# A Mamba-style mixer and a top-1 expert layer: earlier first weights, paired small products, order row by transfers, last tiles singly

## Chip, cores and metric

One Trainium2 chip, eight NeuronCores in two dies of four (cores 0 to 3 and 4 to 7). The same program runs on all eight, with no exchange between them. The metric is the device time of the slowest core, in microseconds.

## What is computed

The input is x of shape (2, 8192, 1024). Cut to what matters:

```python
# mixer
u  = layernorm(x)                         # per token
xs, z = split(u @ W_in.T)                 # 2 x 2048 channels
xc = silu(causal_conv4(xs) + conv_b)      # depthwise, over tokens
dt = xc @ W_x[:32].T                      # 32 values per token
a  = softplus(dt @ W_dt.T + b_dt)         # 2048 channels
m  = (xc * a * silu(z)) @ W_out.T + u
x  = x + layernorm(m)
# expert layer
v  = layernorm(x)
e  = argmax(v @ W_router)                 # one of 4 experts per token
h  = gelu(v @ W1[e] + b1[e])              # 4096 values per token
y  = layernorm_affine(h @ Wo + bo + v)
x  = x + layernorm(y)
```

## The kernel before

Each core takes 2048 tokens (16 tiles of 128) and three tokens ahead of them for the convolution. Products are in bf16 and accumulate in PSUM. The engines' programs are written out by hand, one function each (`sp`, `pool`, `pe`, `dve`, `act`), and synchronised by named semaphores; nothing plans the order but the order of the lines.

*First products.* For each half of 1024 tokens a loop runs over 16 groups of 128 channels, 32 steps `gs` in all. Step `gs` multiplies the channels of xs and of z (`mix_group`, L607). ScalarE copies xs, VectorE convolves (`dve_conv`), ScalarE applies silu, VectorE multiplies by silu(z). Two steps later `pe_xp` (L640) adds this group's part of dt: two matmuls of 32 columns of weights over 512 tokens each, into PSUM banks 4 and 5, both at partitions 0 to 31. After each half `dve_dt` (L978) copies the two banks into the tile dt of 32 partitions. `pe_dt` (L651) multiplies dt by a 32x128 block of W_dt, 64 units `u` of 128 channels by 512 tokens. Units always come in twos, one after the other, into two banks. Units 0 to 19 run in batches within the steps 19 to 30, the others in the tile loop. ScalarE makes softplus of them, two at a time, and VectorE multiplies (`dve_ya`).

*Tile loop.* For each of 16 tiles: out-projection (`pe_outproj`, L669), statistics on VectorE, the small root on POOL, the residual, which SyncE stores to DRAM (x2_tok), the second layer norm, stored too (ln2_tok), transposes, logits, and the rank of each token within its expert. Before this loop POOL loads the expert weights 4 to 6 (`load_w1`), into three buffers wq.

*Handover.* VectorE computes the tables that assign token chunks to experts (`dve_tables`). SyncE loads beta behind the tile loop's last stores. POOL issues the loads of weights 0 to 3 (wa) once the out-projection is finished, then gathers 19 chunks of 128 tokens from ln2_tok (L420). TensorE transposes each chunk (`pe_win_transpose`, L745) and VectorE copies it to xsT (L901), so the tokens stand by expert in 11 windows. `pe_first_row` (L749) does the first two groups of 128 hidden channels from wa, window by window, while VectorE already copies the chosen expert's piece of weights 4 to wc (`dve_weights`, L1088).

*Expert stage.* Groups g = 4 to 63: a pair of groups makes one hidden row m = g // 2. For each of 11 windows VectorE copies 512 columns of weights from wq to wc, TensorE does four matmuls (`pe_expert`, L774), and after the second group ScalarE applies gelu into h (`act_gelu`). One load of 512 KB is needed per group, a load may start when the group three before is copied, and VectorE copies one group ahead of TensorE. In the first even groups `pe_order` (L724) makes the order row, which says which token stands at each sorted place: rounds 0 to 4 multiply selectors with the inverse permutation, ScalarE copies each piece into `row` on one partition (`act_order`, L1301). Round 5, ahead of group 14, turns the row into a column with 16 products of one column each:

```python
else:
    for i in range(NT):
        ins = t.matmul(PS[6][:, i:i + 1], T["row"][0:1, 128 * i:128 * (i + 1)], T["negh"][0:1, 0:1],
                       start=True, stop=True)
    ins.then_inc(S["oc_pe"], 1)
```

VectorE scales it into idxc after its copies of group 16. The tile `row` lies where the rows 19 and up of h are written.

*Last product and end.* h @ Wo: tiles 0 to 7 in two halves of 512 output columns with weights in six buffers (L562), tiles 8 to 11 (L576) and 12 to 15 (L587) with weights that POOL loads into the finished part of h. Bank j takes tile j, or column half b. The expert windows s and s + 7 share a bank, so bank 0 is free only after the gelu of window 7:

```python
s = min(j, 6)
t.wait_ge(S["g_act"], NWIN * 31 + (s + 8 if s < 4 else s + 1))
```

POOL gathers v (`init_y`, L478) and x2 by idxc and scatters the result to y_out (L463). VectorE adds bo (L1128), evacuates the banks and sums (`dve_evac`, L1135). Then one loop over f works on three tiles at once: the mean of tile f (L938), the two passes with gamma and beta of tile f - 1 (L945, L946), the last pass of tile f - 2 (L955). ScalarE makes the two roots of each tile (`final_rstd`, L1247: Square with a sum L1250, Ln L1252, Exp L1254) and the second scaling (L1266). In this loop tiles 8 to 11 are evacuated at f = 7, and tiles 12 to 15 at f = 12 to 15.

Of the kernel before, what the change touches and what calls it, by code (L numbers as in the profile page):

```python
# [37 lines left out]
def pack_weights(inp):  # L38
# [6 lines left out]
    d["w_x_t"] = C(f["L0_attn_W_x"][:32].T.reshape(16, 128, 32).transpose(1, 0, 2))  # L45
    d["w_dt_t"] = C(f["L0_attn_W_dt"].T.reshape(32, 2048))
# [32 lines left out]
    "w_x_t": [128, 16, 32], "w_dt_t": [32, 2048], "b_dt_p": [128, 16], "w_out_t": [128, 16, 1024],  # L79
# [11 lines left out]
    "lg_pe", "oh_ve", "rk_pe", "pos_ve", "inv_pe", "inv_ve", "ix_pe", "or_pe", "or_act", "oc_pe", "ord_ve",  # L91
# [12 lines left out]
def hrow(m):  # L104


    if m == 0:
        return 0
    return 31 * TOK + WIN if m == 1 else (m - 1) * TOK


def hslot(s):
    return s * TOK if s < 31 else 31 * TOK + WIN
# [5 lines left out]
def build():  # L119
    nc = bacc.Bacc("TRN2", target_bir_lowering=False)  # L120
    dr = {k: nc.dram_tensor(k, s, F32, kind="ExternalInput").ap() for k, s in DRAM_IN.items()}
    y_out = nc.dram_tensor("y_out", [TOK, D], F32, kind="ExternalOutput").ap()
    ln2_tok = nc.dram_tensor("ln2_tok", [TOK, D], BF16).ap()
# [8 lines left out]
    for name, shape, dt, n in (  # L132
            ("id_bf", [128, 128], BF16, 256), ("up_bf", [128, 128], BF16, 256),
            ("one_bf", [128, 128], BF16, 256), ("conv_w", [128, 64], F32, 256),
            ("conv_b", [128, 16], F32, 64), ("b_dt", [128, 16], F32, 64),
            ("wx", [128, 512], BF16, 1024), ("wrt", [128, 32], BF16, 64), ("b1", [128, 128], F32, 512),
# [20 lines left out]
    sb("b1w", [128, NWIN * 32], F32, offs["conv_w"])  # L157
    assert offs["wrt"] - offs["conv_w"] >= NWIN * 128
# [5 lines left out]
    sb("wdt", [32, 2048], BF16, R4)  # L164
# [107 lines left out]

    def tp_bank(i):

        return PB[6] if i < 12 else PB[4 + i % 2]
# [9 lines left out]
    with contextlib.ExitStack() as es:  # L285
# [22 lines left out]
        def sp(s):  # L308
# [13 lines left out]
            for t in range(NT):  # L322
# [23 lines left out]
        def pool(g):  # L346
# [29 lines left out]
            for i in range(9):  # L376
# [5 lines left out]
                if i == 7:  # L382
                    g.dma_start(out=T["wx"][:].rearrange("p (k f) -> p k f", f=32),
                                in_=dr["w_x_t"][:]).then_inc(S["smallw"], 16)
# [17 lines left out]
            for n in range(4, 7):  # L402
# [9 lines left out]
            for n in range(4):  # L412
                g.dma_start(out=wa[n][:], in_=dr["w1_t"][n]).then_inc(WA[n], 16)
# [18 lines left out]
            g.wait_ge(S["ord_ve"], 1)  # L432
# [910 lines left out]
```

## Time and profile before

| what | value |
|---|---|
| time, median of 3 runs | 1040.6 us (1039.74 to 1042.42) |
| time of the profiled execution | 1040.47 us |
| its span on core 3, the slowest | 1038.7 us |
| span of the fastest core | 1015.7 us |
| TensorE matmuls busy | 940.4 us (91%) |
| VectorE busy | 614.3 us (59%) |
| ScalarE busy | 501.3 us (48%) |
| POOL busy | 223.1 us (21%) |

The span runs from the first to the last instruction of a core; the time has 1.8 us more around it. A busy TensorE is not TensorE at its peak, as matmuls are pipelined and their ends are modelled. In the chain of waits each piece is either work on an engine, the time of a transfer, or "issue", a time in which nothing that the profile shows was waited for; "another core or an unknown queue" is a release for which the profile finds no source.

### The profile page before, as it was taken

How to read it: one execution, taken by the hardware profiler on the slowest of the kernel's cores; microseconds unless marked ns; L12 is line 12 of the kernel's file. 1: busy time of each engine (PE TensorE's matmuls, PEld its weight loads, DVE VectorE, ACT ScalarE, POOL GpSimd, SP SyncE). 2: the span in 40 equal slices, each digit the busy share in tenths (PEclk: the TensorE clock that was granted, in tenths of full speed). 3: DMA queues.
4: the chain of work that ended last, by engine and by line, in shares of the span. 5: the costliest groups of instructions: out<-in, count | busy, mean ns of one | idle time of the engine just before them, and what ended most of it. 6: DMA issues, size and time to landing. Idle time of an engine off the chain costs nothing.

```text
span 1038.7 us, 18474 instructions; the slowest of 8 cores (1015.7 to 1038.7 us)
## 1 busy us (share of the span) xinstructions
PE 940.4 (91%) x6405; PEld 549.2 (53%) x6405; DVE 614.3 (59%) x1683; ACT 501.3 (48%) x942; POOL 223.1 (21%) x385
## 2 busy tenths in 40 slices
PE   2799999899999999932999999999999999999991
PEld 1344444334334445522888888888886444444440
DVE  4598677578766888781544555555552320256963
ACT  4465444477776764220355455555554000064863
POOL 4232211111102222226001111111114111134531
PEclk9899999899999999965899999999999999999996
DMA  9666556465524445867067577777778968987551
GB/s 229 154 136 140 73 71 111 71 103 82 91 36 128 125 129 160 136 131 214 12 102 120 86 123 123 118 115 118 123 121 142 272 88 119 171 196 251 182 196 68
DMA packets 51938, 134.14 MB, mean 129 GB/s; under 512 B 5923, under 2 KB 14371, under 8 KB 51846
## 3 DMA queue, kind: packets, MB, share of 16 engines
q0 software_dynamic: 41472, 101.84, 53.6%
q1 hardware_dynamic: 10374, 31.12, 10.7%
q8 instruction: 52, 0.85, 0.3%
q14 instruction: 40, 0.33, 0.1%
HBM read 179.44 MB, written 20.98 MB: 193 GB/s over the span
## 4 chain that ended last, share of the span: by engine, by line
PE 84%; DVE 7%; issue 3%; another core or an unknown queue 2%; ACT 2%; DMA 1%; POOL 1%; DVEq 0%; SPq 0%; ACTq 0%; POOLq 0%
PE ps L774 23%; PE ps L607 21%; PE ps L562 11%; PE ps L669 10%; PE ps L587 5%; PE ps L576 5%; PE ps L759 2%; DVE wc L1096 2%; PE ps L660 2%; PE ps L646 1%; DVE acc L975 1%; DMA x<-x_loc 1%; PE ps L745 1%; PE ps L690 1%
## 5 line engine op out<-in xcount | busy, mean ns | idle before, releaser
L774 PE MATMUL ps<-xsT,wc 128*128 128x256 bf16 (+1 forms) x2640 | 263.1, 259 | 3.7 <-ACT h L1318 0.3
L774 PEld LDWEIGHTS ps<-xsT,wc 128*128 128x128 bf16 x2640 | 223.6, 98 | 42.9 <-DVE wc L1096 12.3
L607 PE MATMUL ps<-lnT,win 128*128 128x512 bf16 (+1 forms) x1152 | 237.1, 362 | 5.4 <-issue 3.7
L1318 ACT ACTIVATE h<-ps,b1w 128x256 f32 (+1 forms) x352 | 157.3, 447 | 162.7 <-PE ps L774 104.8
L1096 DVE COPY wc<-wq 128x512 bf16 x660 | 154.3, 289 | 121.3 <-PE ps L774 115.3
L607 PEld LDWEIGHTS ps<-lnT,win 128*128 128x128 bf16 x1152 | 102.1, 99 | 137.6 <-issue 27.6
L975 DVE SCALAR_TENSOR_TENSOR acc<-xs,conv_w,acc 128x512 f32<-128x512 bf16 x192 | 129.8, 744 | 0.0
L669 PE MATMUL ps<-wout,y 128*128 128x512 bf16 x512 | 116.0, 379 | 0.0
L562 PE MATMUL ps<-wq,h 128*128 128x512 bf16 x512 | 110.7, 379 | 1.7 <-ACT h L1318 1.7
L1250 ACT ACTIVATE junk<-Y,fsc 128x1024 bf16<-128x1024 f32 x32 | 36.5, 1140 | 148.1 <-DVE fsc L938 141.4
L469 POOL DMA_DIRECT2D wq<-w_t x60 | 31.8, 530 | 280.7 <-DVE wc L1096 252.5
L562 PEld LDWEIGHTS ps<-wq,h 128*128 128x128 bf16 x512 | 50.0, 98 | 62.0 <-issue 1.8
L669 PEld LDWEIGHTS ps<-wout,y 128*128 128x128 bf16 x512 | 47.7, 98 | 62.0 <-issue 9.1
L1135 DVE SCALAR_TENSOR_TENSOR Y<-ps,Y 128x512 f32<-128x512 f32 x32 | 21.9, 690 | 84.3 <-PE ps L562 71.0
L370 POOL DMA_DIRECT2D win<-w_in_t x64 | 35.4, 553 | 166.6 <-PE ps L607 166.5
L972 DVE TENSOR_SCALAR acc<-xs,conv_w 128x512 f32<-128x512 bf16 x64 | 30.4, 487 | 51.8 <-ACT xs L1285 51.7
L1285 ACT CAST xs<-ps 128x512 bf16<-128x512 f32 x64 | 37.3, 590 | 46.6 <-PE ps L607 46.6
L587 PE MATMUL ps<-h 128*128 128x512 bf16 x256 | 55.4, 379 | 0.0
L576 PE MATMUL ps<-h 128*128 128x512 bf16 x256 | 55.4, 379 | 0.0
L1292 ACT ACTIVATE ps<-ps,b_dt 128x512 f32<-128x512 f32 x64 | 39.7, 660 | 16.4 <-PE ps L660 16.4
L1192 ACT ACTIVATE sz<-ps 128x512 bf16<-128x512 f32 x64 | 37.1, 594 | 21.2 <-PE ps L607 20.0
L358 POOL TENSOR_SCALAR ve<-mv 128x1 f32<-128x1 f32 (+1 forms) x49 | 11.8, 240 | 148.0 <-DVE mv L801 147.8
(171 smaller groups left out, 932.2 us busy)
## 6 DMA issues: line engine op xcount, KB each, us to landing
wq<-w_t POOLq DMA_DIRECT2D x60, 512.0 KB, 5.6
x<-x_loc SPq DMA_DIRECT2D x32, 512.0 KB, 5.7
win<-w_in_t POOLq DMA_DIRECT2D x64, 256.0 KB, 4.3
x_tok<-x SPq DMA_DIRECT2D x16, 512.5 KB, 8.3
wq<-wo_t POOLq DMA_DIRECT2D x16, 512.0 KB, 7.5
h<-wo_t POOLq DMA_DIRECT2D x7, 1024.0 KB, 12.1
wout<-w_out_t POOLq DMA_DIRECT2D x8, 512.0 KB, 7.1
ln_tok<-ln SPq DMA_DIRECT2D x16, 256.0 KB, 3.2
```

Source lines behind the costliest of these rows:

```text
L562: ins = t.matmul(PS[j][:], h[:, a:a + 128], wq[i][:, 512 * k:512 * (k + 1)], start=(m == 0), stop=(m == 31), skip_group_check=True)
L576: ins = t.matmul(PS[b][:], h[:, c:c + 128], h[:, wc:wc + 512], start=(m == 0), stop=(m == 31), skip_group_check=True)
L587: ins = t.matmul(PS[b][:], h[:, c:c + 128], h[:, wc:wc + 512], start=(m == 0), stop=(m == 31))
L607: ins = t.matmul(PS[q % 4][:, 0:n], win[slot][:, 128 * k:128 * (k + 1)], lnT[:, k, c0:c0 + n], start=(k == 0), stop=(k == 7))
L669: t.matmul(PS[bank][:], yv[:, k, 128 * it:128 * (it + 1)], wout[:, k, 512 * half:512 * (half + 1)], start=(k == 0), stop=False, skip_group ...
L774: ins = t.matmul(ps_slot(s), wc[:, 512 * s + 128 * k:512 * s + 128 * (k + 1)], xs_slot(s)[:, 4 * kh + k, :], start=(kh == 0 and k == 0 and ...
L975: v.scalar_tensor_tensor(o, src, wcol, o, ALU.mult, ALU.add).then_inc(S["cv_ve" if tap == 3 else "cv_tap"], 1)
L1096: v.tensor_copy(wc[:, 512 * s:512 * (s + 1)], wq[r][:, bass.ds(e, 512)]).then_inc(S["wc_ve"], 1)
L1192: s.activation(sz[gs % 2][:, 512 * j:512 * (j + 1)], PS[q % 4][:], AF.Silu).then_inc(S["mix_act"], 1)
L1285: s.copy(dst[:, 4 + 512 * j:4 + 512 * (j + 1)], PS[q % 4][:]).then_inc(S["mix_act"], 1)
L1292: s.activation(ps[:], ps[:], AF.Exp, bias=T["b_dt"][:, n % 16:n % 16 + 1]).then_inc(S["ex_act"], 1)
L1318: s.activation(h[:, bass.ds(v + hrow(m), width(w))], ps, AF.Gelu, bias=T["b1w"][:, 32 * w + m:32 * w + m + 1]).then_inc(S["g_act"], 1)
```

## The change

- The weights of `pe_xp` are doubled to 64 columns and those of `pe_dt` stand four times, on all 128 partitions. The second matmul of a pe_xp pair writes partitions 64 to 127 of its bank, so it uses other columns of the array. dt is a tile of 128 partitions; a unit of `pe_dt` takes the 32 rows that its channel parity and its token block name, so the two of a pair use other rows of the array.
- POOL loads the weights 2 to 6 before the tile loop, and 0 and 1 right behind, after pe_xp has ended and 20 units are multiplied. Two of the buffers lie where wc will be, so VectorE copies the pieces of weights 4 only after the first row.
- `row` holds integers. SyncE stores it to DRAM and reads it back as a 128x16 column, ahead of beta. Round 5 of `pe_order` and VectorE's scaling are gone.
- The banks of the last product are taken in the order 6, 4, 5, 7, 0, 1, 2, 3. The rows of h have one layout, and POOL loads the later Wo rows one step earlier.
- The loop over f ends with tile 11. Tiles 12 to 15 follow one by one, each written to a second Y buffer. The second mean is subtracted on VectorE, x2 gets its own mean added ahead, and the second scaling is part of the last pass.

```diff
 weights and tiles
-    "w_x_t": [128, 16, 32], "w_dt_t": [32, 2048]
+    "w_x_t": [128, 16, 64], "w_dt_t": [128, 2048]
-    sb("dt", [32, 2048], BF16, R3 + 118944)
+    sb("wx", [128, 1024], BF16, R3 + 127136)
+    sb("dt", [128, 1024], BF16, R3 + 118944)
-    for i in range(4):
-        sb(f"wa{i}", [128, 2048], BF16, R3 + 16384 + 4096 * i)
+    for i in range(2):
+        sb(f"wa{i}", [128, 2048], BF16, R3 + 120992 + 4096 * i)
+        sb(f"wa{2 + i}", [128, 2048], BF16, R1 + 12288 + 4096 * i)
-    sb("row", [128, TOK + WIN], F32, R3 + 81920)
+    sb("row", [128, TOK + WIN], I32, R3 + 81920)
+    def out_bank(i):
+        return PS[(6, 4, 5, 7, 0, 1, 2, 3)[i]]
 def sp
+            s.wait_ge(S["or_act"], 5)
+            s.dma_start(out=order, in_=T["row"][0:1, 0:TOK]).then_inc(S["ord_out"], 16)
+            s.wait_ge(S["ord_out"], 16)
+            s.dma_start(out=T["idxc"][:], in_=order[0].rearrange("(t p) -> p t", p=128),
+                        allow_slow_non_contiguous=True).then_inc(S["ord_in"], 16)
             s.wait_ge(S["sp_pe"], 64)
             s.dma_start(out=T["beta"][:], in_=dr["bgb_t"][2]).then_inc(S["beta"], 16)
 def pool
             g.wait_ge(S["xc_act"], 32)
-            for n in range(4, 7):
+            for n in range(2, 7):
+                load_w1(g, n)
+            g.wait_ge(S["xp_pe"], 32)
+            g.wait_ge(S["ya_ve"], 20)
+            for n in range(2):
                 load_w1(g, n)
...
             g.wait_ge(S["op_pe"], NT)
-            for n in range(4):
-                g.dma_start(out=wa[n][:], in_=dr["w1_t"][n]).then_inc(WA[n], 16)
...
-            g.wait_ge(S["ord_ve"], 1)
+            g.wait_ge(S["ord_in"], 16)
...
-                g.wait_ge(*wo_read(8 + min(kg + 1, 7)))
+                g.wait_ge(*wo_read(8 + kg))
 def pe
-                if g % 2 == 0 and g <= 14:
+                if g % 2 == 0 and g <= 12:
                     pe_order(t, g // 2 - 2)
...
-                    if c == 0 and j == 6:
-                        t.wait_ge(S["ord_ve"], 1)
-                    elif c == 0:
-                        s = min(j, 6)
-                        t.wait_ge(S["g_act"], NWIN * 31 + (s + 8 if s < 4 else s + 1))
+                    if c == 0:
+                        t.wait_ge(S["or_act"] if j == 0 else S["g_act"], 5 if j == 0 else NWIN * 31 + j + 4)
 def pe_xp
-                ins = t.matmul(PS[4 + j][0:32, :], T["wx"][:, 32 * s16:32 * s16 + 32],
+                ins = t.matmul(PS[4 + j][64 * j:64 * j + 64, :], T["wx"][:, 64 * s16:64 * s16 + 64],
 def pe_dt
-            t.matmul(dt_buf(u)[0][:], T["wdt"][:, 128 * c:128 * (c + 1)], T["dt"][:, 512 * blk:512 * (blk + 1)],
-                     start=True, stop=True).then_inc(S["sp_pe"], 1)
+            r = 64 * (blk % 2) + 32 * (c % 2)
+            t.matmul(dt_buf(u)[0][:], T["wdt"][r:r + 32, 128 * c:128 * (c + 1)],
+                     T["dt"][r:r + 32, 512 * (blk // 2):512 * (blk // 2 + 1)], start=True, stop=True,
+                     tile_position=(r, 0)).then_inc(S["sp_pe"], 1)
 def dve
-                if s >= 2:
-                    dve_weights(v, 4, turns[0][s - 2], ereg)
-            for s in turns[0][NWIN - 2:]:
-                dve_weights(v, 4, s, ereg)
-            for g in range(5, 64):
+            v.wait_ge(S["f1_pe"], 2 * NWIN)
+            for g in range(4, 64):
...
-                if g == 16:
-                    v.wait_ge(S["oc_pe"], 1)
-                    v.tensor_scalar(T["idxc"][:], PS[6][:, 0:16], -2.0, None, ALU.mult).then_inc(S["ord_ve"], 1)
...
-                if 12 <= f < NT:
-                    for half in range(2):
-                        fa += 1
-                        dve_evac(v, fa, 2 * (f - 12) + half, f, half)
...
+            for t in range(12, NT):
+                z, x2, k = Y[t - 12], T[f"x2g{t % 5}"], 8 * t
+                for half in range(2):
+                    fa += 1
+                    dve_evac(v, fa, 2 * (t - 12) + half, t, half)
+                v.wait_ge(S["ev_ve"], fa)
+                dve_mean(v, t)
+                v.wait_ge(YS[t - 12], 32)
+                v.wait_ge(S["fin1_ve"], t + 1)
+                after(v.scalar_tensor_tensor(z[:], Y[t - 8][:], fsc[:, k:k + 1], T["gamma"][:], ALU.add, ALU.mult))
+                v.wait_ge(S["rs1_act"], t + 1)
+                after(v.scalar_tensor_tensor(z[:], z[:], fsc[:, k + 2:k + 3], T["beta"][:], ALU.mult, ALU.add,
+                                             accum_out=fsc[:, k + 3:k + 4]))
+                after(v.tensor_scalar(fsc[:, k + 4:k + 5], fsc[:, k + 3:k + 4], -1.0 / D, None, ALU.mult))
+                v.tensor_scalar(z[:], z[:], fsc[:, k + 4:k + 5], None, ALU.add).then_inc(S["fin2_ve"], 1)
+                v.wait_ge(GG[t % 5], 16 * (t // 5 + 1))
+                after(v.tensor_scalar(x2[:, 0:D], x2[:, 0:D], x2[:, D:D + 1], None, ALU.add))
+                v.wait_ge(S["nrm2_act"], t + 1)
+                v.scalar_tensor_tensor(z[:], z[:], fsc[:, k + 6:k + 7], x2[:, 0:D], ALU.mult, ALU.add
+                                       ).then_inc(S["res_ve"], 1)
 def act
-            for f in range(NT + 1):
-                if f < NT:
+            for f in range(13):
+                if f < 12:
...
+            for tile in range(12, NT):
+                s.wait_ge(S["fin1_ve"], tile + 1)
+                final_rstd(tile, 0, 0).then_inc(S["rs1_act"], 1)
+                s.wait_ge(S["fin2_ve"], tile + 1)
+                final_rstd(tile, 4, 1).then_inc(S["nrm2_act"], 1)
```

## Rows read from the trace of the kernel before

**Rows 1.** spans and mean granted clock, two of the eight cores

```profile
core 3: 1038.7 us, clock 0.957
core 4: 1022.5 us, clock 0.965
```

**Rows 2.** the page's part 5: line, operation, count | busy us, mean ns | idle us before

```profile
L669 PE MATMUL ps<-wout,y 128*128 128x512 bf16 x512 | 116.0, 379 | 0.0
```

**Rows 3.** the chain of waits, first products: start us, us, what

```profile
200.02 0.53 PE ps L660 x2
200.55 0.54 PE ps L646 x2
201.09 3.56 PE ps L607 x16
```

**Rows 4.** the chain, core 3, tile loop to expert products

```profile
475.49 6.09 another core or an unknown queue
...
482.30 11.73 another core or an unknown queue
...
521.48 8.49 PE ps L774 x88
```

**Rows 5.** the chain of core 4 over the same stretch

```profile
468.73 6.41 DMA xg<-ln_tok,idxw
...
505.72 8.49 PE ps L774 x88
```

**Rows 6.** POOL's instructions, core 3: start us, us, line, operation

```profile
467.70 1.06 POOL L420 DMA_INDIRECT xg<-ln_tok,idxw  x1 [13.31 <-DVE idxw L1076]
```

**Rows 7.** stretches of core 3: length, PE, PEld, DVE, ACT, POOL busy, clock, DMA share, GB/s

```profile
467.00:471.00 4.00, 0.00 (x0) 0.00 (x0) 1.59 (x9) 0.00 (x0) 2.75 (x3) 0.50 1.00 201
487.00:491.00 4.00, 0.00 (x0) 0.00 (x0) 0.00 (x0) 0.00 (x0) 1.92 (x3) 0.75 0.77 223
491.00:495.00 4.00, 0.12 (x2) 0.15 (x3) 0.95 (x2) 0.47 (x1) 0.72 (x1) 0.50 0.12 45
...
583.00:795.00 212.00, 207.53 (x2096) 175.73 (x2094) 120.67 (x517) 117.27 (x263) 26.38 (x49) 1.00 0.74 119
```

**Rows 8.** the page's part 6, DMA issues: count, KB each, us to landing

```profile
wq<-w_t POOLq DMA_DIRECT2D x60, 512.0 KB, 5.6
...
ln_tok<-ln SPq DMA_DIRECT2D x16, 256.0 KB, 3.2
wa<-w_t POOLq DMA_DIRECT2D x4, 512.0 KB, 12.6
```

**Rows 9.** the chain, expert stage

```profile
565.38 4.91 PE ps L735 x32
...
582.39 7.19 PE ps L774 x76
591.23 7.19 PE ps L774 x76
```

**Rows 10.** the page's part 5, first matmuls of the last product

```profile
L562 PE MATMUL ps<-wq,h 128*128 128x512 bf16 x512 | 110.7, 379 | 1.7 <-ACT h L1318 1.7
```

**Rows 11.** the page's part 5, two kinds of VectorE's instructions

```profile
L1135 DVE SCALAR_TENSOR_TENSOR Y<-ps,Y 128x512 f32<-128x512 f32 x32 | 21.9, 690 | 84.3 <-PE ps L562 71.0
...
L972 DVE TENSOR_SCALAR acc<-xs,conv_w 128x512 f32<-128x512 bf16 x64 | 30.4, 487 | 51.8 <-ACT xs L1285 51.7
```

**Rows 12.** instructions near the end, in order of time: start us, us, engine, line

```profile
996.90 1.28 DVE L955 SCALAR_TENSOR_TENSOR Y<-Y,x2g 128x1024 f32<-128x1024 f32 x1
...
1017.66 1.15 ACT L1250 ACTIVATE junk<-Y,fsc 128x1024 bf16<-128x1024 f32 x1 [7.70 <-DVE fsc L938]
...
1019.26 0.20 ACT L1254 ACTIVATE fsc<-fsc 128x1 f32<-128x1 f32 x1
...
1027.80 1.28 DVE L955 SCALAR_TENSOR_TENSOR Y<-Y,x2g 128x1024 f32<-128x1024 f32 x1 [2.33 <-ACT Y L1266]
```

More of the change, by code:

```diff
@@ L163, in build @@
     assert R3 + 2 * H_COLS <= 229368, R3 + 2 * H_COLS
-    sb("wdt", [32, 2048], BF16, R4)
+    sb("wdt", [128, 2048], BF16, R4)
     sb("beta", [128, 1024], F32, R4)
@@ L585, in pe @@
                         c = hrow(m) + 128 * tile
-                        wc = hslot(m) + 512 * half
-                        ins = t.matmul(PS[b][:], h[:, c:c + 128], h[:, wc:wc + 512],
+                        wc = hrow(m) + 512 * half
+                        ins = t.matmul(out_bank(b)[:], h[:, c:c + 128], h[:, wc:wc + 512],
                                        start=(m == 0), stop=(m == 31))
@@ L727, in pe_order @@
                 t.wait_ge(S["or_act"], r)
-            if r < 5:
-                for c in range(4 * r, min(4 * r + 4, NCH)):
-                    j = 128 * (c - 4 * r)
-                    ins = t.matmul(PS[6][0:1, j:j + 128], T["sel"][:, c:c + 1], T["inv"][:], start=True, stop=True)
-                ins.then_inc(S["or_pe"], 1)
-            else:
-                for i in range(NT):
-                    ins = t.matmul(PS[6][:, i:i + 1], T["row"][0:1, 128 * i:128 * (i + 1)], T["negh"][0:1, 0:1],
-                                   start=True, stop=True)
-                ins.then_inc(S["oc_pe"], 1)
+            for c in range(4 * r, min(4 * r + 4, NCH)):
+                j = 128 * (c - 4 * r)
+                ins = t.matmul(PS[6][0:1, j:j + 128], T["sel"][:, c:c + 1], T["inv"][:], start=True, stop=True)
+            ins.then_inc(S["or_pe"], 1)
         def pe_win_transpose(t, s):
@@ L923, in dve @@
             v.wait_ge(S["beta"], 16)
-            for f in range(NT + 3):
+            for f in range(14):
                 if f == 7:
@@ L1134, in dve_evac @@
             c = 2 * tile + half
-            v.scalar_tensor_tensor(yh, PS[bank][:], 1.0, yh, ALU.mult, ALU.add, accum_out=T["sums"][:, c:c + 1]
+            v.scalar_tensor_tensor(yh, out_bank(bank)[:], 1.0, yh, ALU.mult, ALU.add, accum_out=T["sums"][:, c:c + 1]
                                    ).then_inc(S["ev_ve"], 1)
@@ L1249, in final_rstd @@
                 k = 8 * tile + c
-                after(s.activation(T["junk"][:], Y[tile % 8][:], AF.Square, bias=fsc[:, k:k + 1],
-                                   accum_out=fsc[:, k + 1:k + 2]))
+                if tile >= 12 and c == 4:
+                    after(s.activation(T["junk"][:], Y[tile - 12][:], AF.Square, accum_out=fsc[:, k + 1:k + 2]))
+                else:
+                    after(s.activation(T["junk"][:], Y[tile % 8][:], AF.Square, bias=fsc[:, k:k + 1],
+                                       accum_out=fsc[:, k + 1:k + 2]))
                 after(s.activation(fsc[:, k + 2:k + 3], fsc[:, k + 1:k + 2], AF.Ln, scale=1.0 / D,
```

87 lines of the change are left out of this document (43 added, 44 removed).

## The prediction

> **What bounds it now.** I read the spans of the cores first. Core 3 ends 16 us after core 4, and the list of cores shows the same for their dies, although all run the same program [rows 1]; the time is set by core 3. Next come the page's groups and the chain of waits: the out-projection's matmuls have no idle time before them [rows 2], and in the first products the small products stand in the same unbroken chain as the large ones [rows 3]. So whatever shortens TensorE's own list there shortens the span. The third view is the chain between the tile loop and the first expert products. On core 3 it holds two waits, 6.09 and 11.73 us, whose releaser is no engine or queue of that core; the expert products start at 521.5 [rows 4]. On core 4 the chain waits 6.4 us for the first gathered chunk and then holds only work; the same products start at 505.7 [rows 5]. That is the whole difference of the two. Core 3 issues its first gather at 467.7 [rows 6]. Its DMA engines are then full (share 1.00), stand at 0.77 in the middle of the stall and at 0.12 when it ends [rows 7]. The list of DMA issues says what fills them: four loads of the first weights, 12.6 us each to land [rows 8]. Then come one odd period in the expert stage [rows 9], a short wait at the start of the last product [rows 10], and the end, where VectorE and ScalarE work on alone after the last matmul [rows 11, 12].
>
> **Paired tiles.** A pair of small products costs 0.53 to 0.54 us now, one large matmul 3.56/16 = 0.2225 [rows 3]. So a pair is 2 x 0.2225 plus 0.09 around it. Both kinds already use only a part of the array (32 columns of weights, or 32 rows), so the 0.09 is paid now and stays. After the change the two of a pair stand on different column or row groups and write different banks; if they stream together, a pair costs 0.2225 + 0.09 = 0.31 and saves 0.22. There are 32 pairs of each kind. About four stand next to a wait for ScalarE or VectorE (where the halves of the sequence change, and the last before the out-projection) and save nothing, so 60 x 0.22 = **-13.2**. Bounds: 0 if they run in turn, 64 x 0.27 = -17.3 if a pair cost half of now. I take -13.2, as the 0.09 is in the row. The Trainium skill (TensorEngine Tiling (Array Packing), Key Properties) says that a change of tiling mode drains the array while tiles of one mode run independently. Were a drain paid between the two of a pair as well, the sum would be 13.2 smaller. VectorE's copies of the dt rows keep their number and their length along the free axis, so they cost the same; the larger weight loads (256 KB more read for wx, 768 KB for wdt) lie between loads that are six buffers ahead: 0, at worst 1 us at the start.
>
> **First weights in the tile loop.** Four loads of 512 KB leave POOL's queue behind the tile loop [rows 8] and go in front of it; the load of beta also leaves the stretch, since SyncE now first waits for the order row. In front of the tile loop POOL issues four more DMAs before its first small operation, which waits for the first tile anyway. The 2 MB meet three loads already there. The x tiles behind them are requested at least two tile periods before use, a period being at least 2 x (3.56 + 0.53) = 8.2 us [rows 3]: 16 us of cover. Were the 2 MB served first, at 5.6 us per 512 KB [rows 8], they'd be 22 - 16 = 6 us late, the upper bound; I take 0, because the two queues share the engines. The copies of the first weight chunks can no longer run during the first row, since they write where two of the early loads lie; but TensorE waits for ScalarE's last activation there, for about as long as one copy takes: 0.
> What it gives at the gathers: the first chunk lands 6.4 us after issue on core 4 [rows 5]; the nearest transfer of its size outside the crowded stretch is the 256 KB store, 3.2 us [rows 8]. So core 4 gains 3.2. From the landing core 4 needs 505.7 - 475.1 = 30.6 us to the expert products, nearly all TensorE. If the stall goes, core 3 does the same: issue at 467.7, landing 3.2 later, then 30.6, start at 501.5 instead of 521.5: **-20.0**. If the stall stays, it ends with the gathers' traffic, whose pace is POOL's issue in both kernels: about -2.
>
> **Order row.** The last of six order steps turns the row with 32 pieces on TensorE, 4.91 us [rows 9]. From its start to 582.39 are 17.0 us, which hold one pair of groups; the next pair takes 8.84 [rows 9]. Without the step: **-8.2**. In its place come one 8 KB store and one read of 2048 elements of 4 bytes, on the engines that carry the weights (share 0.74 [rows 7]). A weight load is due every 4.42 us, lands in 5.6 [rows 8] and has 8.84 us from release to use, so 3.2 us of slack; each engine has 26% of 4.42, 1.15 us, to spare per load. The read is at most 2048/16 = 128 packets on each engine. If one of c us goes between each of a load's 8 packets per engine, nothing is lost up to c = 0.14; beyond, (8c - 1.15) x 16 - 3.2. The upper bound of c is the store of 128 rows of 2 KB that lands in 3.2 us [rows 8], 8 rows per engine: 0.40, a loss of 29.6. I take 0, as 4 bytes are far from 2 KB. The Trainium skill (DMA: Bandwidth & Descriptors, Rules for kernel authors) says that a strided last dimension becomes one descriptor per element, and that a rearranged access pattern is the slow way to transpose; by it all 128 packets are there. On SyncE only beta is queued behind the two transfers; on ScalarE the wait for the store comes at row 19, over 100 us later; POOL needs the result only for the last stage.
>
> **Start of the last product.** Its first bank is now one that no activation holds: **-1.7**, the idle time in its row [rows 10]. The loads for the second half of the tokens go one step earlier: 0, TensorE doesn't wait there.
>
> **Last four tiles.** The kernel before ends with a pass of VectorE at 1027.8 to 1029.1 [rows 12], two tiles' work after the last matmul. The change looks as if it left one tile. But VectorE is behind: its last pass of tile 11 stands at 996.9 to 998.2 [rows 12], long after that tile's sums. In the new order the four half evacuations (0.69 each [rows 11]) and two passes (1.28 each) ahead of it are gone, and about 1.0 of waiting for ScalarE comes in (an estimate): 996.9 - 2.8 - 2.6 + 1.0 + 1.3 = 993.8. Then each of four tiles is one serial chain: evacuations 1.38, mean 0.25, Square to the root 1.80 (1017.66 to 1019.46 in [rows 12]), pass 1.28, mean 0.30, subtraction, hand-over 0.1, 1.80 again, pass 1.28. The subtraction over 1024 elements is bounded by 0.49 (512 elements, one operand) and 1.28 (1024, two operands) [rows 11, 12]; I take 0.88, between. One tile is 9.07, four 36.3, end 1030.1: **+1.0** (-0.6 to +2.6). If VectorE were not behind, it would be -4.0.
>
> **Sum.** -13.2 - 8.2 - 1.7 + 1.0 = -22.1 for all cores. The profiled execution took 1040.5 (span 1038.7), as the median of 1040.6 does. Core 3 with the stall gone: 1040.5 - 22.1 - 20.0 = 998.4. Core 4: 1022.5 + 1.8 - 22.1 - 3.2 = 999.0. **Forecast 999.**
>
> **Rivals.** (1) *The stall stays*: 1040.5 - 22.1 - 2 = 1016. For it: it outlasted the full queues, at a share of 0.77. Against it: core 4 gathered at the same pace without it, so it needs something near its limit, and the change takes the full queues away just where it begins. Chance 0.34; the forecast has 0.50. (2) *The change doesn't do what it says*: the pairs run in turn. Then 1012 (1029 with the stall). Against it: different groups and different banks; for it: nothing in this trace shows two matmuls at once. Chance 0.13. (3) *The read of the order row blocks the weights, and the kernel gets slower*: from c = 0.36 on the loss passes the 24 us that are left with the stall in place; at 0.40 it gives 1016 + 30 = 1046. Chance 0.03; the same 3.2 us for 128 rows of 2 KB speak against it.
>
> **Numbers.** The likeliest case alone spans 993 (pairs at their best, subtraction at its lower bound) to 1006 (x tiles late). With the stall case (1012 to 1021) the range is 993 to 1022; left out are pairs in turn with the stall, and the blocked weights. A change of 0.3% is about what a measurement of this kernel can tell from none. Faster 0.95, same 0.02, slower 0.03: all cases but the third lie far below 1037.
>
> **What would show it.** Pairs: chain pieces of 0.31 instead of 0.53. Stall: no wait on an unknown releaser near 475 us, and both dies within 2 us. Order row: no matmul from the row, even periods of 8.84, no wait of VectorE for weights near the read. Last product: idle 0. End: VectorE without a gap from tile 12 on, and a tile behind when the last matmul ends. I am wrong if the dies still differ by 15 us, or if the stretch after the last matmul shrinks by 4 us.

## The result, and the profile after

The changed kernel takes 1026.67 us (median of 4 runs, 1025.41 to 1030.3) against 1040.38 for the kernel before: ratio 0.9872, 95% interval 0.9859 to 0.9884. It is faster by 13.7 us. The forecast of 999 is missed by 28 us, and the range, which began at 993 and ended at 1022, does not hold the result. It lies nearest to the first rival (the stall stays, 1016), and beyond it by 11 us. Executions in which one die ran at a much lower granted clock (0.80 to 0.93) are left out of the numbers below.

The first view is the list of the cores, after the change; the profiled execution took 1030.3 and is the longest of the four.

```profile
core 1: 1028.2 us, clock 0.958
...
core 3: 1022.3 us, clock 0.960
core 4: 1008.1 us, clock 0.966
...
die 0 (median of its cores): 1022.9 us, clock 0.959
die 1 (median of its cores): 1006.0 us, clock 0.967
```

Both dies are some 15 us faster than before the change (medians 1037.7 and 1021.6), and they differ by as much as before. So the gain is common to all cores, and what was to go on one die is still there. The next table tells where the time went. Each number is the mean over the four cores of a die, taken from the first and last start of the matmuls or DMA issues of that line.

| stretch | before, cores 0-3 | after, cores 0-3 | before, cores 4-7 | after, cores 4-7 |
|---|---|---|---|---|
| first product to first out-projection | 274.5 | 267.4 | 273.9 | 268.1 |
| tile loop, first to last start of the out-projection | 145.8 | 145.2 | 146.7 | 144.8 |
| last out-projection to first gather | 23.6 | 23.6 | 23.6 | 23.6 |
| first gather to first transpose of a chunk | 6.4 | 3.6 | 6.3 | 3.7 |
| first gather to first expert product | 53.6 | 54.8 | 36.8 | 36.5 |
| first expert product to first of the last product | 273.9 | 265.5 | 273.0 | 265.6 |
| last product | 220.7 | 220.8 | 220.7 | 220.7 |
| last matmul to last scatter's issue | 13.1 | 13.6 | 13.1 | 14.4 |

**Pairs.** The instructions of core 1 in order of time show the xp products of neighbouring steps in the first half and then in the second, first of the kernel before:

```profile
91.77 0.61 PE L646 MATMUL ps<-xc,wx 128*32 128x512 bf16 x2
99.97 0.60 PE L646 MATMUL ps<-xc,wx 128*32 128x512 bf16 x2
...
231.60 0.60 PE L646 MATMUL ps<-xc,wx 128*32 128x512 bf16 x2
239.84 0.61 PE L646 MATMUL ps<-xc,wx 128*32 128x512 bf16 x2
```

and of the kernel after:

```profile
92.76 0.41 PE L653 MATMUL ps<-xc,wx 128*64 128x512 bf16 x2
100.76 0.41 PE L653 MATMUL ps<-xc,wx 128*64 128x512 bf16 x2
...
229.29 0.41 PE L653 MATMUL ps<-xc,wx 128*64 128x512 bf16 x2
237.44 0.41 PE L653 MATMUL ps<-xc,wx 128*64 128x512 bf16 x2
```

The two of a pair now end 0.20 us earlier (in the chain of waits such a pair is 0.34 instead of 0.54), and a step of the first half takes 8.00 instead of 8.20 us. In the second half the step shown takes 8.15 instead of 8.24; twelve steps, most of which hold a dt pair as well, take 94.5 instead of 96.7, so 0.19 each for savings of 0.20 and mostly 0.21 more. A saving on TensorE arrives whole only where TensorE is what ends last.

**Tile loop.** Here is the chain of waits on core 3 at the same place of a tile, before:

```profile
373.98 0.22 PE ps L673 x4
374.20 0.03 issue
374.23 0.61 PE ps L690 x8
374.83 0.53 PE ps L660 x2
375.36 3.56 PE ps L669 x16
```

and after:

```profile
364.07 0.22 PE ps L682 x4
364.30 0.45 issue
364.75 0.61 PE ps L699 x8
365.36 0.32 PE ps L668 x2
...
374.30 0.61 PE ps L699 x8
```

The dt pair takes 0.32 instead of 0.53, and an issue piece of 0.45 has come in ahead of the eight transposes. A tile here holds two such pairs, so 0.42 us are saved on TensorE and 0.42 come in as waiting: from transposes to transposes it is 9.55 us in both kernels (364.75 to 374.30).

**Gathers.** The chain of core 4, which has no stall, is now led by GpSimd's issue:

```profile
460.06 1.11 POOL xg L428
...
464.02 4.69 DMA xg<-ln_tok,idxw
...
468.76 1.03 PE ps L748 x8
```

The instructions of core 3 over its stall, in order of time (the bracket is the idle time of the engine and its releaser; "remote" is none that the profile can name):

```profile
466.84 0.69 DVE L904 COPY xsT<-ps 128x1024 bf16<-128x1024 bf16 x1 [3.48 <-PE ps L748]
...
467.67 1.01 PE L748 MATMUL ps<-id_bf,xg 128*128 128x128 bf16 x8 [2.10 <-DVE xsT L904]
...
468.48 3.62 PE L762 MATMUL ps<-xsT,wa 128*128 128x256 bf16 x16
...
478.95 0.95 POOL L428 DMA_INDIRECT xg<-ln_tok,idxw  x1 [0.27 <-issue]
482.22 0.69 DVE L904 COPY xsT<-ps 128x1024 bf16<-128x1024 bf16 x1 [14.69 <-remote]
482.45 0.94 POOL L428 DMA_INDIRECT xg<-ln_tok,idxw  x1 [2.56 <-remote]
```

TensorE has done the transposes for which VectorE waits by 468.7, and VectorE's copy starts at 482.22. TensorE itself was released by VectorE's copy within 0.2 us. GpSimd, which waits for the same counter of TensorE, goes on at 482.45. So the increments that TensorE makes arrive late, some 14 us, while those of VectorE are in time. ScalarE's first activation of the products that end at 472.10 starts at 486.18, released by the same unknown. That is what the unknown releaser in [rows 4] was.

**Expert stage and last product.** The chain of core 3 from the group in which the order row used to be turned:

```profile
547.63 8.60 PE ps L777 x88
...
557.89 7.19 PE ps L777 x76
...
566.73 7.19 PE ps L777 x76
```

The regular period of 8.84 is there (557.89 to 566.73), but the step ahead of it takes 10.26. The page's group of the last product's matmuls has 0.1 us of idle time where [rows 10] had 1.7:

```profile
L569 PE MATMUL ps<-wq,h 128*128 128x512 bf16 x512 | 110.8, 379 | 0.1
```

**End.** VectorE and GpSimd on core 1; TensorE's last matmul starts at 1005.3:

```profile
999.70 1.29 DVE L966 SCALAR_TENSOR_TENSOR Y<-Y,fsc,x2g 128x1024 f32<-128x1024 f32 x1 [1.19 <-ACT fsc L1272]
1000.90 0.69 DVE L1150 SCALAR_TENSOR_TENSOR Y<-ps,Y 128x512 f32<-128x512 f32 x1
...
1009.73 0.68 DVE L1150 SCALAR_TENSOR_TENSOR Y<-ps,Y 128x512 f32<-128x512 f32 x1
...
1017.35 1.28 DVE L966 SCALAR_TENSOR_TENSOR Y<-Y,fsc,x2g 128x1024 f32<-128x1024 f32 x1 [1.18 <-ACT fsc L1272]
1018.91 0.96 POOL L472 DMA_INDIRECT y_out<-Y,idxc  x1 [7.85 <-DVE Y L966]
```

A tile takes 8.83 us (1000.90 to 1009.73), and the last one is begun 4.1 us after its sums are ready.

### The profile page after: what moved, and what is told of

It is laid out like the page before. It is cut to its first block, busy times and chain, and to the rows that moved or that the text cites. A ratio compares the mean times of both kernels' runs of the same rounds, so it can differ in the third digit from the quotient of the medians.

```text
span 1028.2 us, 18421 instructions; the slowest of 8 cores (1005.1 to 1028.2 us)
## 1 busy us (share of the span) xinstructions
PE 922.3 (90%) x6373; PEld 543.3 (53%) x6373; DVE 620.1 (60%) x1690; ACT 494.9 (48%) x934; POOL 221.8 (22%) x385
## 2 busy tenths in 40 slices
DMA packets 54099, 134.67 MB, mean 131 GB/s; under 512 B 7988, under 2 KB 16308, under 8 KB 54007
## 4 chain that ended last, share of the span: by engine, by line
PE 79%; DVE 8%; issue 5%; DMA 3%; ACT 2%; another core or an unknown queue 1%; POOL 1%; DVEq 0%; SPq 0%; POOLq 0%; ACTq 0%
PE ps L777 23%; PE ps L614 22%; PE ps L569 11%; PE ps L678 10%; PE ps L583 5%; PE ps L762 2%; DVE wc L1111 2%; DMA y_out<-Y,idxc 1%; DMA x<-x_loc 1%; PE ps L668 1%; DVE acc L990 1%; PE ps L748 1%; PE ps L653 1%; PE ps L699 1%
## 5 line engine op out<-in xcount | busy, mean ns | idle before, releaser
L1268 ACT ACTIVATE junk<-Y,fsc 128x1024 bf16<-128x1024 f32 x28 | 31.9, 1139 | 144.1 <-DVE fsc L972 137.0
L376 POOL DMA_DIRECT2D win<-w_in_t x64 | 35.3, 551 | 162.9 <-PE ps L614 162.9
L1225 ACT COPY ln2T<-ps 128x1024 bf16<-128x1024 bf16 x16 | 16.2, 1012 | 56.1 <-PE ps L699 56.1
```

## Experiments

Each run comes from the changed kernel unless it says otherwise. A run given without a ratio rests on one execution. Where the stall stands goes with the chip that a run was made on: on three chips it was on cores 4 to 7 in every execution, on the fourth, as in the profiles before and after, on cores 0 to 3. (In one execution of the kernel before, cores 0 and 1 had spans as long as cores 4 to 7, 1036 to 1038 us, at the same granted clock of 0.957; it has no trace.) I compare stretches of a core, as in the table, with those of the changed kernel.

### The tile loop's ring

`dve_order`: VectorE's second statistics of a tile go behind the ranks and the one-hot row.

```diff
                     ins.then_inc(S["t_ve"], 1)
-                    stats(33 + i, 128, xt[sl][:, 0:512], xt[sl][:, 512:1024], S["bn2_ve"], 12)
                 if 4 <= it < NT:
                     dve_ranks(v, it - 4, after)
...
                     v.tensor_add(ohs[:, i + 1, :], ohs[:, i, :], oh[:, i, :]).then_inc(S["oh_ve"], 1)
+                    stats(33 + i, 128, xt[sl][:, 0:512], xt[sl][:, 512:1024], S["bn2_ve"], 12)
```

> The changed kernel, with VectorE's second statistics of a tile moved behind the ranks and the one-hot row, so that TensorE's eight transposes are released earlier. Theory (the gain of the pairs in the tile loop is eaten by a ring TensorE, ScalarE, VectorE, TensorE with a period of 9.55 us): the issue piece of 0.45 us ahead of the transposes goes, the period of tiles 5 to 11 falls to 9.1, the tile loop gets 3 us shorter, ratio to the kernel before about 0.984. Rival (TensorE is held by something else, such as its own sequencer): no change of the period, ratio 0.987.

Measured: 1022.51 us, ratio 0.982 (0.977 to 0.9871), an interval that overlaps that of the changed kernel; the stage is clearer. The tile loop is 139.3 us instead of 144.8. Its chain of waits on core 0:

```profile
364.43 0.22 PE ps L682 x4
364.65 0.45 PE ps L699 x8
365.10 0.32 PE ps L668 x2
...
373.59 0.45 PE ps L699 x8
```

The issue piece is gone, the eight transposes take 0.45 instead of 0.61 as they follow other work at once, and the period is 8.94. The theory holds, and 5.5 us come out, more than the 3 expected: a period loses 0.61, not the issue piece alone, and tiles on either side of 5 to 11 gain too.

`dt_single`: the dt pairs go back onto the same rows of the array.

```diff
-            r = 64 * (blk % 2) + 32 * (c % 2)
+            r = 64 * (blk % 2)
```

> The changed kernel, with the two small products of a dt pair on the same rows of the array (the xp pairs stay). Each of the 32 pairs costs 0.53 instead of 0.32 us. Theory (the tile loop from tile 5 on is bound by the ring of 9.55 us, in which these pairs don't lie): first products 2.1 us longer (10 pairs), tile loop 2 us longer (the 10 pairs of tiles 0 to 4), then the period stays 9.55 and the issue piece ahead of the transposes shrinks to 0.03. Rival (the pairs are worth their time everywhere): tile loop 4.6 us longer.

Measured: 1035.5 us in all; first products 268.6 and 269.7 us (means of the dies) against 267.4 and 268.1, and 237.5 from first to last xp product against 236.2, so about 1.3 longer where 2.1 were expected; tile loop 147.7 against 144.8. Of these 2.9 us 1.7 are a low clock at the loop's start (16 matmuls in 5.25 us instead of 3.56); 1.2 are left, where 2 were expected. Afterwards the period is 9.54 with issue pieces of 0.02 and 0.03. Twenty-two pairs of 0.21 would be 4.6. So the pairs were worth about a quarter of their time in the tile loop.

`xp_single`: both products of an xp pair write the same columns.

```diff
-                ins = t.matmul(PS[4 + j][64 * j:64 * j + 64, :], T["wx"][:, 64 * s16:64 * s16 + 64],
+                ins = t.matmul(PS[4 + j][0:64, :], T["wx"][:, 64 * s16:64 * s16 + 64],
```

> The changed kernel with both small products of an xp pair on the same columns of the array (the dt pairs stay). Theory (a pair saves 0.20 us where TensorE is the bound, half of that in the second half of the sequence where ScalarE and VectorE end some of the waits): the first 15 steps go back from 8.00 and 7.55 us to 8.20 and 7.75, the later ones grow by 0.1 on average, first products 4 us longer in all, tile loop unchanged at 144.8. Rival (the second half is held by VectorE and ScalarE alone): only 3 us longer.

Measured: the steps of the first half are 8.21 and 7.76 us, those of the second 0.12 longer than with pairs (twelve steps take 95.9 instead of 94.45), first products 5.6 us longer, more than the 4 expected. The rival is out. In all it is 1035.1 us. The tile loop is 144.5 on two cores and 146.2 on six, which begin it at a low clock.

### The stall in the gathers

`gather_three` and `gather_two`: the number of gathers under way is held at three or two.

```diff
                 if c >= 16:
                     g.wait_ge(S["xt_pe"], c - 15)
+                if c >= 2:
+                    g.wait_ge(GX[(c - 2) % 16], 16 * ((c - 2) // 16 + 1))
```

> The changed kernel, but each gather of a chunk waits until the gather three before it has landed. If the stall on cores 0 to 3 comes from the number of gathers under way (about four now), it shrinks by several us, and cores 0 to 3 start the expert products near 500 us. If it comes from what each gather does (its form, its 128 rows) or from the bytes moved, it stays and ends with the last gather, 15 us or more longer than on cores 4 to 7, which lose under 2 us.

> The same with the gather two before it. If the number under way counts: no stall at all, all cores start the expert products together, 19 gathers at about 1.9 us each, some 505 us. If it does not: the stall lasts until the last gather, which is now later, so cores 0 to 3 start the expert products at 520 us or later.

Measured: with three, 1028.5 us, and one die is still 17 us behind (medians 1006.0 and 1022.8): from first gather to first expert product it needs 53.5 us against 37.5 on the other. By itself this run came out as the rival has it, that the number does not count. Yet a limit of three changes little, as the gathers last 26 instead of 22.4 us. With two, 1017.29 us, and the list of cores shows no slower die:

```profile
die 0 (median of its cores): 1013.3 us, clock 0.966
die 1 (median of its cores): 1014.0 us, clock 0.966
```

From first gather to first expert product all cores take 43 to 47 us. That is 10 less than the 54.8 of the stalled die and 8 more than the 36.5 of the other, because a gather is now issued only when an older one has landed, as GpSimd's rows on core 4 show:

```profile
462.05 0.94 POOL L430 DMA_INDIRECT xg<-ln_tok,idxw  x1 [1.34 <-DMA xg<-ln_tok,idxw]
463.51 0.94 POOL L430 DMA_INDIRECT xg<-ln_tok,idxw  x1 [0.52 <-issue]
465.58 0.95 POOL L430 DMA_INDIRECT xg<-ln_tok,idxw  x1 [1.12 <-DMA xg<-ln_tok,idxw]
```

`before_two`: the same two lines in the kernel before, with its four weight loads in front of the gathers.

> The kernel before, with nothing changed but that at most two gathers of chunks are under way. If the stall of the kernel before is the same as that after the change, made by the number of gathers under way and not by the four weight loads in front of them: it is gone although these loads are still there, all cores start the expert products within 4 us of each other, near 513 us, and the ratio is 0.993 (core 3 gains 18, and loses 9 by the slower gathers). If the weight loads in front make it: one die is 15 us behind as before, ratio 1.00 or more.

Measured: 1034.55 us, ratio 0.9938 (0.9921 to 0.9955). The dies are alike:

```profile
die 0 (median of its cores): 1028.9 us, clock 0.964
die 1 (median of its cores): 1029.6 us, clock 0.964
```

So the stall goes although the weight loads stay, and no engine waits for the unknown releaser at the gathers any more. The loads were not its cause. The cores start the expert products between 509.9 and 516.8, 7 us apart where 4 were expected.

`gather_plain`, `idx_linear` and `idx_spread` ask what it is in a gather. The first takes a plain load of 128 rows in its place; the second keeps the indirect form but names rows 0, 1, 2 and so on; the third gives each unused slot a row of its own.

```diff
-                g.indirect_dma_start(out=T[f"xg{c % 16}"][:], out_offset=None, in_=ln2_tok, ...
+                g.dma_start(out=T[f"xg{c % 16}"][:], in_=ln2_tok[128 * (c % 16):128 * (c % 16) + 128, :]
```
```diff
-            v.tensor_copy(T["idxw"][:], PS[7][:, 40:40 + NCH]).then_inc(S["idx_ve"], 1)
+            v.tensor_copy(T["idxw"][:, 0:16], kt[:, K_TID:K_TID + 16])
+            v.tensor_copy(T["idxw"][:, 16:19], kt[:, K_TID:K_TID + 3]).then_inc(S["idx_ve"], 1)
```

> The changed kernel, with the 19 gathers replaced by plain loads of 128 rows that lie together. Left out of the computation: the sorting of the tokens by expert ahead of the expert products. If the indirect form (descriptors made by GpSimd at run time) makes the stall: it is gone, cores 0 to 3 start the expert products within 2 us of cores 4 to 7, near 495 us. If the bytes do (4.9 MB on each core at about 200 GB/s): the stall is there as before, since plain loads are issued even faster.

> The changed kernel with its indirect gathers, but the list of rows is 0, 1, 2 and so on instead of the sorted one. Left out of the computation: the sorting of the tokens by expert ahead of the expert products. If the indirect form makes the stall, it stays on one die, 15 us or more over the other. If the rows that are asked for make it (scattered rows, or the one row that all unused slots name), it is gone, as with the plain loads, and all cores start the expert products near 496 us.

> The changed kernel, but a slot of a window that holds no token names row 128c+p of its own instead of row 0. Of 2432 slots 384 hold none, so row 0 is read 385 times in 27 us on each core. (Token 0 gets another row's result.) If that one row makes the stall, it is gone, both dies are within 2 us, total near 1008. If the scattered order of the rows or the indirect form makes it, it stays, total near 1026.

Measured: plain loads 1010.79 us, dies at 1006.1 and 1004.5, although they are issued every 0.53 us and up to 14 of them are under way; linear rows 1030.84 with the stall; spread rows 1028.33 with the stall, here as the list of cores shows it:

```profile
die 0 (median of its cores): 1008.0 us, clock 0.966
die 1 (median of its cores): 1023.7 us, clock 0.959
```

Neither which rows are asked for nor the bytes make the stall: the indirect form does.

`gather_mixed`: the odd chunks come by plain loads.

> The changed kernel with every second gather (the odd chunks) replaced by a plain load of 128 rows that lie together; ten indirect gathers are left. Left out of the computation: the sorting of the tokens by expert for the odd chunks. If the number of indirect gathers under way makes the stall (two at a time here, four transfers in all): it is gone or under 3 us, all cores start the expert products near 496 us. If it takes only some indirect gathers among many transfers under way: one die is still 10 us or more behind the other.

Measured: 1014.37 us; the expert products start between 492.8 and 499.1. Cores 2 and 3 are the last, core 3 with two waits of 3.88 us on the unknown releaser. The stall has all but gone with the same number of bytes. Of the total, 8 us are another delay: core 3's last product takes 229.1 us instead of 220.8, where VectorE is late. So it is the indirect gathers that count, their number under way or the pace of their issue: in the runs without the stall one is issued each 1.9 to 2.2 us instead of 1.22, and these runs don't separate the two.

`weights_behind`: the first four weight loads go back behind the tile loop.

```diff
             g.wait_ge(S["op_pe"], NT)
+            for n in range(4):
+                load_w1(g, n)
             for i in range(3):
```

> The changed kernel with the four loads of the first weights moved back behind the tile loop, as in the kernel before. Theory (the stall stands on its own, full queues or not, and the early loads only shorten the way of the first chunk): first chunk 3 us later on the die without the stall, its start of the expert products 0 to 3 us later; the other die starts them where its gathers end, at most 1 us off; ratio to the kernel before 0.987 (0.986 to 0.990). Rival (the early loads cost time in the tile loop that hides what they save): the tile loop gets shorter by 1 us or more, ratio 0.985 or less.

Measured: 1027.87 us, ratio 0.9885 (0.9858 to 0.9913). The first chunk's transposes start 0 to 3 us later; from first gather to expert products it is 37.5 instead of 36.5 on the die without the stall and 53.8 on the other. The tile loop is unchanged. This part of the change gives no measurable time while the stall is there.

### The order row and the end

`row_back`: the sixth order step on TensorE and VectorE's conversion come back, the two transfers go.

```diff
-                if g % 2 == 0 and g <= 12:
+                if g % 2 == 0 and g <= 14:
                     pe_order(t, g // 2 - 2)
...
+            if r == 5:
+                for i in range(NT):
+                    ins = t.matmul(PS[6][:, i:i + 1], T["row"][0:1, 128 * i:128 * (i + 1)], T["negh"][0:1, 0:1],
+                                   start=True, stop=True)
```

> The changed kernel with the order row turned on TensorE as in the kernel before (a sixth order step of 32 small products, and VectorE's conversion), no transfers for it. Theory (the step cost 6.5 us and not 8.2, because without it VectorE's lateness of 1.4 us shows one period earlier): from the first expert product to the last product's first matmul 271.5 to 272.1 us instead of 265.6 on cores where the clock falls after the step, 3 us less on cores where it does not. If the transfers had slowed the weights, the difference would be under 5 us.

Measured: 1033.2 us in all; from the first expert product to the last product 270.3 to 270.5 on three cores and 271.9 to 272.2 on five, against 265.4 to 265.7. The chain of core 3:

```profile
557.19 4.63 PE ps L734 x32
561.81 10.74 PE ps L778 x88
...
574.21 7.19 PE ps L778 x76
...
583.05 7.19 PE ps L778 x76
```

The step costs its 4.63 us, and 88 products behind it take 10.74 instead of 8.60; the 10.26 step that stands in the changed kernel is gone. All together that is 6.6 us on the mean of the five cores (6.8 between the two chains shown: 17.02 and 10.26). On the three others it is 4.9. The kernel before has the same split: on core 6, whose granted clock stays at 1.00 there, the 32 small products take 3.66 us instead of 4.91 and the whole stretch 270.6 instead of 273.9.

`order_and_two`: dve_order and gather_two together. `end_two`: the same with tiles 12 and 13 in the pipelined list and only 14 and 15 finished singly. `end_none`: the same with no single tile.

```diff
-            for t in range(12, NT):
+            for t in range(14, NT):
                 z, x2, k = Y[t - 12], T[f"x2g{t % 5}"], 8 * t
```

> The changed kernel with VectorE's order in the tile loop changed (its second statistics behind the ranks) and at most two gathers under way. The tile loop is 5.4 us shorter, the stall is gone from both dies, and the gathers take 36 us at 1.96 us each: all cores start the expert products near 498.5 us and the total is 1012, ratio 0.973. If a core whose work is shifted to another time stalls again, the total stays above 1017.

> The kernel of order_and_two, but only the last two tiles are finished singly; tiles 12 and 13 go through the pipelined list as in the kernel before. A single tile takes VectorE 8.8 us, a pipelined one 5.9. Theory (the gain of the single tiles is lost because VectorE is still 4.4 us behind when the last sums are ready): with 5.9 for two of the four it has caught up, it starts the last tile when TensorE ends it, and the stretch from the last matmul to the last scatter falls from 13.6 to 9.5 us: ratio lower by 0.004, about 0.970. Rival (something else at the end, POOL's wait for scatters, sets it): no change, 0.974.

> The kernel of order_and_two with no tile finished singly (the end of the kernel before). Theory: the stretch from the last matmul to the last scatter is 13.1 us as in the kernel before, against 13.6 with four single tiles, so the ratio is the same within 0.001, about 0.974. If the single tiles of the change gained what they aim at, this kernel is slower by 4 us, 0.978.

| | median us | ratio | last matmul to last scatter, eight cores |
|---|---|---|---|
| order_and_two (four single) | 1014.24 | 0.9742 (0.9723 to 0.9761) | 13.1 to 18.3 |
| end_none | 1011.0 | 0.9711 (0.9692 to 0.9731) | 13.1 |
| end_two | 1007.95 | 0.9691 (0.9675 to 0.9707) | 9.0 |

The instructions of end_two near its end on core 4, whose last matmul starts at 985.4:

```profile
985.85 0.69 DVE L1158 SCALAR_TENSOR_TENSOR Y<-ps,Y 128x512 f32<-128x512 f32 x1 [1.52 <-PE ps L596]
...
994.43 0.96 POOL L474 DMA_INDIRECT y_out<-Y,idxc  x1 [9.45 <-DVE Y L974]
```

VectorE now waits for TensorE at the last tile, which it did not in the rows of the changed kernel. The theory holds. With four single tiles the end is even less favourable than I expected, as VectorE's lateness differs between cores: without any, the kernel is faster than with four (0.9711 against 0.9742), where I had them equal. end_two beats both kernels, by 32 us the one before and by some 19 us the changed one.

## Why the prediction was right or wrong

**The step that failed** is the forecast that the stall on one die goes with the full queues (-20.0, taken with a chance of 0.50). The argument was that the change takes the full queues away just where the stall begins. before_two shows the stall gone with the weight loads in place, and the changed kernel shows it without them; what matters in the runs is the indirect gathers, how many are under way (three to five before and two to four after, where the landings can be read) or how fast they are issued. [Rows 7] spoke against my choice: the stall outlasted the full queues at a share of 0.77. The rival was right that it stays until the gathers end. Its -2 was wrong: the stretch became 1.2 us longer on average (core 1: 57.0 against 53.5 before). The stall does not hang on when the first chunk lands, as weights_behind shows with 53.8. And its end does not follow from GpSimd's pace alone: the last gather itself waits for one of TensorE's late increments, so from first to last gather core 1 takes 29.1 us (26.4 before) where a core without the stall takes 22.7 or less.

**Paired tiles**, -13.2 predicted. The mechanism and the size of one pair were right: 0.32 and 0.34 in the chain instead of 0.53 and 0.54, where 0.31 was expected. The Trainium skill (TensorEngine Tiling (Array Packing), Key Properties) says that tiles of one mode run independently and that a drain is paid when the mode changes; by that rule two products of one mode can overlap, and the trace agrees: a pair loses 0.20 to 0.21 us, nearly one matmul of 0.22. What the 0.09 to 0.12 around it is, no run shows. The count of pairs on the path was wrong. From the first xp pair to the last but one core 1 went from 242.0 to 236.2 us, -5.8: 0.20 for each of the early pairs, some 0.10 for each of the later ones, dt pairs counted in. The tile loop gave -1.0 (tile loops begun at full clock, 145.8 and 144.8). Together -6.8. In the tile loop a ring bounds the period: TensorE's transposes, ScalarE's copy and softplus, VectorE's products, sums, statistics and one-hot row, and again the transposes. It took 9.55 us before, hardly above what TensorE's own list took. The trace of before had the sign of it: issue pieces of 0.03 ahead of transposes that took 0.61 instead of 0.45, every tile. I read 0.0 idle time in [rows 2] as proof that TensorE alone was the bound; it was a tie.

**Order row and last product.** Predicted -8.2 and -1.7, measured -8.4 together on cores 0 to 3. The step that failed here is the size of the order row. The -1.7 is right. The order row was worth 6.5 to 6.7: I compared 17.0 us with a regular period of 8.84, but the step also covered 1.4 us by which VectorE's chunk copies fall behind when that stage settles, and these now show (10.26 ahead of the first 8.84). Part of the row's cost was the clock after it, as row_back shows on the cores that pay 4.9 only, and core 6 of the kernel before, whose stretch fell by 4.9 in all instead of 8.4. The read of single elements cost nothing visible. The Trainium skill (DMA: Bandwidth & Descriptors, Rules for kernel authors) says that a strided last dimension becomes one descriptor for each element. The trace agrees: packets under 512 bytes rise from 5923 to 7988, by 2065, for which 2048 single elements account. They find room beside the weights, as c = 0 supposed.

**First weights.** The landing came 2.8 us sooner (3.2 predicted), but on the die without the stall the expert products start only 0.3 us sooner after the first gather. GpSimd's issue of one gather each 1.2 us takes the place of the landing: its pieces stand in core 4's chain. What is late next was the question I didn't ask here. The tile loop did not suffer, as predicted.

**Last four tiles**, +1.0 with -0.6 to +2.6: measured 0 to +2.7 on eight cores, +0.5 and +1.3 on average. Its mechanism was right: VectorE is behind, and a tile takes 8.83 (9.07 predicted). end_two shows what the shorter chain is worth when VectorE is not behind: -4.1 against end_none, where I had named -4.0.

**The sum.** On core 1, the slowest after in the profiled execution, 1037.4 became 1028.2. The stages give: first products -4.4, tile loop -1.0, gathers +3.5, expert stage and start of the last product -8.4, last product +0.3, end +0.5, start of the first product +0.3, together -9.2. The case "stall stays" had -24.1 for these. The difference of 15 is 6.4 of the pairs, 5.5 of the gathers, 1.5 of the order row, and 1.4 in which core 1 took longer from its first product to its first xp pair (36.9 us against 35.4); that stretch differs from core to core, 35.3 to 37.0, in both kernels.

**Left open.** What holds TensorE's increments back, why mostly on one die, always the same on a given chip, and why a limit of three gathers under way is too many for it. A limit on their pace alone, without a limit on their number, wasn't tried, so which of the two counts is not shown.

## What to carry to other kernels

An engine with no idle time may share the bound with a ring of waits that passes through it: before counting a saving, look for small issue pieces and for operations that take longer cold than in a stream, and work out the ring's period. When one of several equal cores is late on an unknown releaser, vary the number of transfers of each kind under way, and the pace of their issue, since a limit can cost less than the stall. And a shorter chain at the end pays only if the engine that runs it has caught up; make the list ahead of it cheap first, and shorten only the last tiles.

## What the runs showed of the hardware that was not expected

With an indirect gather of 128 rows of 2 KB issued each 1.22 us on each core, three to four of them under way, the semaphore increments of TensorE reached VectorE, ScalarE and GpSimd late on the four cores of one die, by some 14 us on core 3 of the changed kernel and 18 us on core 7 of idx_linear, while VectorE's were in time. With at most two under way, one each 1.9 to 2.2 us, there was no such wait; with at most three the die lost 11 to 20 us; and with plain loads of the same size none. The die was the same in every execution on one chip, and another on another chip.

The granted clock fell after short waits of TensorE and cost lumps that some cores were spared: about 3 us behind the wait at the change of the halves (in the changed kernel core 1 has a mean clock of 0.83 from 180 to 200 us, at the lower level of 1.2 GHz for a part of them, and core 2 has 1.00, with TensorE idle for 3.7 and 3.9 of these 20 us), 1.7 us at the start of the tile loop, and at the order row 1.7 us in row_back and 3.3 us in the kernel before.
